# Graph network on one core: the eighth tile of each relation chunk is built on the engines instead of gathered

**Trace summary.** How to read it: one execution, slowest core, us unless ns; L and a number is a source line. 1 busy time by engine, 2 the same in 40 slices (tenths; PEclk the granted TensorE clock), 3 DMA queues, 4 the chain that set the end, 5 groups by cost and what they waited for, 6 DMA issues and landing times.

```text
span 9320.6 us, 175661 instructions
## 1 busy us (share of the span) xinstructions
PE 5650.2 (61%) x52500; PEld 4682.8 (50%) x52501; DVE 4882.8 (52%) x7675; ACT 2826.0 (30%) x3338; POOL 6852.0 (74%) x7245
## 2 busy tenths in 40 slices
PE   6888888888888888888888823332333222222222
PEld 5777777677777776666677622222222222222222
DVE  6777777677777776666777622222222232233332
ACT  3444444444444444444444311111111111111111
POOL 5777777677777776777777577777777677777776
PEclk9999999999999999999999955555555555555555
DMA  3333333233333333333333211111111111111111
GB/s 89 74 73 73 72 72 73 66 74 72 73 72 73 73 72 68 75 76 76 79 75 73 71 29 35 35 35 27 35 35 35 32 28 27 28 28 28 28 28 26
DMA packets 672263, 514.46 MB, mean 55 GB/s; under 512 B 315328, under 2 KB 468005, under 8 KB 671975
## 3 DMA queue, kind: packets, MB, share of 16 engines
q0 software_dynamic: 231360, 237.38, 13.6%
q1 hardware_dynamic: 401128, 243.21, 10.4%
q10 hardware_dynamic: 39648, 32.12, 1.0%
HBM read 477.83 MB, written 32.62 MB: 55 GB/s over the span
## 4 chain that ended last, share of the span: by engine, by line
POOL 51%; PE 21%; issue 21%; DVE 3%; DVEq 1%; ACT 1%; DMA 1%; POOLq 1%; ACTq 0%; SPq 0%
POOL gath L499 51%; PE found L729 11%; PE pre L739 3%; PE pre L712 2%; PE sums L720 2%; DVEq L360 1%; PE x_sums L720 1%; PE step_ps L839 1%; DMA gath<-msg_table,idx 0%; PE step_ps L781 0%; DVE mask L916 0%; DVE picked L923 0%; PE step_ps L799 0%; DVE hot L936 0%; PE step_ps L788 0%
## 5 line engine op out<-in xcount | busy, mean ns | idle before, releaser
L499 POOL DMA_INDIRECT gath<-msg_table,idx x4104 | 3896.0, 949 | 1416.4 <-issue 1305.2
L499 POOL DMA_INDIRECT gath<-rel_table,idx x3126 | 2953.2, 945 | 1032.6 <-issue 1031.1
L720 PE MATMUL sums<-m,hot 128*128 128x128 f32 x7840 | 1425.0, 339 | 2015.1 <-DVE m L1217 2007.1
L729 PEld LDWEIGHTS found<-b,mask 128*128 128x128 bf16 x22932 | 2237.2, 100 | 814.4 <-issue 534.2
L729 PE MATMUL found<-b,mask 128*128 128x256 bf16 (+1 forms) x22932 | 2536.7, 271 | 127.1 <-DVE picked L923 126.9
L720 PEld LDWEIGHTS sums<-m,hot 128*128 128x128 f32 x7840 | 1297.9, 251 | 2075.6 <-DVE m L1217 2031.2
L936 DVE TENSOR_TENSOR hot<-col_ps,dst_rel 128x1024 fp32r<-128x1024 f32 x980 | 1194.1, 1219 | 794.7 <-PE sums L720 772.7
L1217 DVE TENSOR_TENSOR m<-pre,m 128x512 fp32r<-128x512 f32 x392 | 270.8, 691 | 1643.1 <-ACT m L679 1642.5
L916 DVE TENSOR_TENSOR mask<-col_ps,row 128x1664 bf16<-128x1664 f32 x590 | 1108.9, 1880 | 0.0
L549 ACT ACTIVATE apart<-place,minus_place 128x1024 bf16<-128x1024 int16 x588 | 675.3, 1148 | 997.4 <-DMA place<-place_dram 835.2
L739 PE MATMUL pre<-w_e_diag,attr 128*128 (+1 forms) x1176 | 714.3, 692 | 428.8 <-issue 412.5
(11 more groups left out here) (120 smaller groups left out, 3162.1 us busy)
## 6 DMA issues: line engine op xcount, KB each, us to landing
place<-place_dram SPq DMA_DIRECT2D x588, 256.0 KB
gath<-msg_table,idx POOLq DMA_INDIRECT x4104
gath<-rel_table,idx POOLq DMA_INDIRECT x3126, 2.4
row<-row_dram SPq DMA_DIRECT2D x590, 64.0 KB
attr<-in_edge_attr SPq DMA_DIRECT2D x588, 64.0 KB
rel_table<-rel_buffer ACTq DMA_DIRECT2D x98, 256.0 KB
idx<-in_src SPq DMA_DIRECT2D x588, 4.0 KB
idx<-rel_sb SPq DMA_DIRECT2D x392, 4.0 KB
```

The source lines that it names most:

```text
L499: pool.indirect_dma_start(gath[:, b * TILES + u, :], None, table, bass.IndirectOffsetOnAxis(ap=idx[b][:, u:u + 1], axis=0)).then_inc(S["ga ...
L720: last = nc.tensor.matmul(to[:, 0:2 * D], hots[:, u, :], parts[:, u, :], start=u == 0, stop=u == TILES - 1)
L729: last = nc.tensor.matmul(found[:, 0:wins * D], mask[q][:, i, :], b3[:, k, CANDIDATES * i:CANDIDATES * i + wins, :].rearrange("p w d -> p ...
```

**Starting point.**

| what | value |
|---|---|
| time, median of three runs | 9321.51 us (9320.08 to 9322.05) |
| profiled execution | time 9322.71 us, span 9320.6 us, mean granted clock 0.758 |
| busy in the span | PE 61%, DVE 52%, ACT 30%, POOL 74% |
| chain that ended last | POOL 51%, PE 21%, issue 21% |
| indirect DMAs | 4104 from msg_table, 3126 from rel_table |
| hot (L936), lower half (L1217), rows copy (L675) | 1.219, 0.691, 0.601 us each |
| relation stretch 5450 to 5500 us | PE 11.55, DVE 13.55, ACT 6.04, POOL 37.81 us busy; clock 0.50 |
| message stretch 1950 to 1955 us | PE 4.57, DVE 3.04 us busy; clock 1.00 |
| one group's transposes and relation tables on PE | 5346.55 to about 5365.3 us |

**Computes.**

```python
# message layer, three times
m_in = jnp.concatenate([x[dst], x[src], edge_attr], axis=1)
m = jax.nn.relu(m_in @ msg_w[l] + msg_b[l])
agg = jax.ops.segment_sum(m, dst, num_segments=n)
x = jax.nn.relu(jnp.concatenate([x, agg], axis=1) @ upd_w[l] + upd_b[l])
...
# relation layer, twice
W = jnp.einsum('rb,bio->rio', coef, bases)
hproj = jnp.einsum('ni,rio->rno', h, W)
msgs = hproj[etype, src]
agg = jax.ops.segment_sum(msgs, dst, num_segments=h.shape[0])
h = agg + h @ wself + bias
...
x = _layernorm(x + _L0_gnn_ref(...)); x = _layernorm(x + _L1_gnn_ref(...))
```

**Change tried.** Relation rounds too fetch only 7 of 8 tiles. For the eighth, the masks and `find` of the message rounds now run on the node features h, which are kept in SBUF and split into three parts before each relation round. VectorE picks each edge's h row (`h_row`), TensorE transposes it, ScalarE copies it to SBUF, and TensorE multiplies it by all 8 relations' weights in one f32 matmul of 512 columns. VectorE multiplies the product by the mask of the edge's type and sums over the 8 relations into the chunk's buffer, from which it goes on as a fetched row would. In this kernel's order, TensorE does the find of the next chunk, the sums of this one, then transpose and typed matmul of the next one; VectorE picks before it builds the mask and the extra one-hots.

```diff
@@ -172,6 +172,13 @@
         row = [sb(f"row{q}", [P, P], F32) for q in range(2)]
         mask = [sb(f"mask{q}", [P, STEPS_HI, P], BF16) for q in range(2)]
         picked = sb("picked", [P, CANDIDATES, D], F32)
+        last_type = sb("last_type", [P, NCH], BF16)
+
+        is_type = places[:, :, :].rearrange("p q e -> p (q e)").bitcast(BF16)[:, 0:NCH * NR] \
+            .rearrange("p (c r) -> p c r", r=NR)
+        typed = apart[:, :, :].rearrange("p u e -> p (u e)").bitcast(F32).rearrange("p (r d) -> p r d", d=D)
+        x_hotT_f = x_hotT[:, :, :].rearrange("p u e -> p (u e)").bitcast(F32)
+        h_row, h_col = x_hotT_f[:, 0:D], x_hotT_f[0:D, D:D + P]
         lo_id = sb("lo_id", [P, STEPS_HI], I32)
         zeros = sb("zeros", [P, GROUP, D], F32)
         squares = a_rest
...
@@ -194,6 +201,8 @@
         ab_ps = [step_ps[s][:, 0:(b - a) * 2 * D].rearrange("p (w d) -> p w d", d=2 * D)
                  for s, (a, b) in enumerate(HALF)]
         rel_ps = [T_ps[0], T_ps[1], pre[0][:, :]]
+        h_col_ps = step_ps[0][0:D, 0:P]
+        typed_ps = pre[1][:, :].rearrange("p (r d) -> p r d", d=D)
 
 
         loaded = sem("loaded")
...
@@ -411,10 +427,11 @@
                 sp.dma_start(row[q][:, :], row_dram[ds(c, 1), :].to_broadcast([P, P])).then_inc(row_loaded[q], 16)
 
             def chunks(S, rnd, rows, following):
-                per, last = (FETCHED, MSG_LAST) if S is M else (TILES, LAST)
-
-                def gathered(i, b, tiles=per):
-                    sp.wait_ge(S["gathered"][b], 16 * (rnd * ((QUADS - 1) * per + last[b]) + per * i + tiles))
+                masked = (rnd if S is M else LAYERS + rnd) * NCH
+
+                def gathered(i, b, tiles=FETCHED):
+                    sp.wait_ge(S["gathered"][b],
+                               16 * (rnd * ((QUADS - 1) * FETCHED + LAST[b]) + FETCHED * i + tiles))
                     sp.sem_inc(S["rows_ready"], 1)
 
                 with sp.Fori(0, QUADS - 1) as i:
...
@@ -507,12 +524,12 @@
                     for b in range(BUFFERS):
                         gather(M, msg_table[l % 2], l, i, b, "z_done", FETCHED)
                 for b in range(BUFFERS):
-                    gather(M, msg_table[l % 2], l, QUADS - 1, b, "z_done", MSG_LAST[b])
+                    gather(M, msg_table[l % 2], l, QUADS - 1, b, "z_done", LAST[b])
             for r in range(RLAYERS):
                 pool.wait_ge(rel_stored, 16 * NW * (r + 1))
                 with pool.Fori(0, QUADS - 1) as i:
                     for b in range(BUFFERS):
-                        gather(R, rel_table[r % 2], r, i, b, "rows_taken")
+                        gather(R, rel_table[r % 2], r, i, b, "rows_taken", FETCHED)
                 for b in range(BUFFERS):
                     gather(R, rel_table[r % 2], r, QUADS - 1, b, "rows_taken", LAST[b])
 
...
@@ -646,7 +663,10 @@
 
             def split_rows(l):
 
-                act.wait_ge(msg_stored, 16 * NG * (l + 1))
+                if isinstance(l, int) and l >= LAYERS:
+                    act.wait_ge(h_kept, NG * (l - LAYERS + 1))
+                else:
+                    act.wait_ge(msg_stored, 16 * NG * (l + 1))
                 act.wait_ge(found_done, NCH * l + 1)
                 with act.Fori(0, NG) as j:
                     group = b_rows[:, ds(j * GROUP, GROUP), :]
...
@@ -665,18 +685,27 @@
             pipeline(act, LAYERS - 1, msg_ahead, msg_cycle,
                      steps=[norm_step, lambda j: rel_step(0, j, 0), lambda j: rel_step(0, j, 1)])
 
+            def copy_column(n):
+
+                act.wait_ge(h_turned, n + 1)
+                act.activation(h_col, h_col_ps, ACT.Copy).then_inc(h_col_copied, 1)
+
             def rel_ahead(n, m, q, c, win):
-                pass
+                if isinstance(c, int) and c == 0:
+                    copy_column(n)
 
             def rel_cycle(n, m, q, c, win):
-                rows = pre[q][:, :].rearrange("p (u d) -> p u d", d=D)
+                rows = pre[0][:, :].rearrange("p (u d) -> p u d", d=D)
                 act.wait_ge(R["rows_ready"], n + 1)
-                act.wait_ge(R["lo_done"], n + 1)
+                act.wait_ge(row_typed, n + 1)
+                act.wait_ge(R["lo_done"], n + 2)
                 act.activation(rows, gath[:, ds((c % BUFFERS) * TILES, TILES), :],
                                ACT.Copy).then_inc(R["rows_taken"], 1)
                 act.wait_ge(R["rows_taken"], n + BUFFERS + 1)
                 act.wait_ge(R["sums_done"], n + 1)
                 act.activation(m2[q][:, :, 0:D], rows, ACT.Copy).then_inc(R["hi_done"], 1)
+                if not (isinstance(c, int) and c == NCH - 1):
+                    copy_column(n + 1)
 
             def last_step(j):
                 t = act.snap(norms, min_val=0)
...
@@ -687,8 +716,10 @@
                 act.reg_add(norms, norms, 1)
 
             for r in range(RLAYERS - 1):
+                split_rows(LAYERS + r)
                 pipeline(act, r, rel_ahead, rel_cycle, ranges=False,
                          steps=[lambda j: rel_step(r + 1, j, 0), lambda j: rel_step(r + 1, j, 1)])
+            split_rows(LAYERS + RLAYERS - 1)
             pipeline(act, RLAYERS - 1, rel_ahead, rel_cycle, ranges=False, steps=[last_step])
 
 
...
@@ -732,15 +763,19 @@
                             start=i == 0 and k == 0, stop=i == STEPS_HI - 1 and k == 2)
                 return last
 
+            def find_row(n, q):
+
+                pe.wait_ge(mask_built, n + 1)
+                pe.wait_ge(found_taken, n + 1)
+                find(q, range(STEPS_HI)).then_inc(found_done, 1)
+
             def msg_ahead(l, n, m, q, c, win):
                 w0, w1 = win[0]
                 pe.wait_ge(M["attr_loaded"][q], 16 * (m + 1))
                 pe.wait_ge(M["lo_done"], n + 1)
                 nc.tensor.matmul(pre[q][:, :], attr[q][:, :],
                                  w_e_diag[:, ds(l, 1), :].rearrange("p a d -> p (a d)"), start=True, stop=False)
-                pe.wait_ge(mask_built, n + 1)
-                pe.wait_ge(found_taken, n + 1)
-                find(q, range(STEPS_HI)).then_inc(found_done, 1)
+                find_row(n, q)
                 with pe.If(w0 < w1):
                     with pe.Fori(w0, w1) as w:
                         k = pe.snap(visits_a, min_val=0)
...
@@ -765,9 +800,27 @@
                     sum_up(sums, hot[q], m2[q]).then_inc(S["sums_done"], 1)
                 return run
 
-            def rel_ahead(n, m, q, c, win):
+            def apply_types(r, n):
+
+                pe.wait_ge(found_picked, LAYERS * NCH + n + 1)
+                carry_wait(pe)
+                nc.tensor.transpose(h_col_ps, h_row, ident_f[:, :]).then_inc(h_turned, 1)
+                pe.wait_ge(h_col_copied, n + 1)
+                pe.wait_ge(typed_taken, n + 1)
+                nc.tensor.matmul(pre[1][:, :], h_col, w_rel[:, r, 0:NR * D], start=True, stop=True
+                                 ).then_inc(typed_done, 1)
+
+            def rel_ahead(r, n, m, q, c, win):
+                find_row(LAYERS * NCH + n, q)
+                if isinstance(c, int) and c == 0:
+                    apply_types(r, n)
+
+            def rel_cycle(r, n, m, q, c, win):
                 pe.wait_ge(R["hot_built"], n + 1)
                 carry_wait(pe)
+                sums_cycle(R, visits_r)(n, m, q, c, win)
+                if not (isinstance(c, int) and c == NCH - 1):
+                    apply_types(r, n + 1)
 
             def msg_tables(t, weights, staged=None):
 
...
@@ -875,9 +928,13 @@
                      settle=settled(pe, M, visits_b),
                      steps=[norm_step, lambda j: rel_step(0, j, 0), lambda j: rel_step(0, j, 1)])
             for r in range(RLAYERS - 1):
-                pipeline(pe, r, rel_ahead, sums_cycle(R, visits_r), settle=settled(pe, R, visits_r),
+                pe.wait_ge(split_lo, NG * (LAYERS + r + 1))
+                pipeline(pe, r, lambda *at: rel_ahead(r, *at), lambda *at: rel_cycle(r, *at),
+                         settle=settled(pe, R, visits_r),
                          steps=[lambda j: rel_step(r + 1, j, 0), lambda j: rel_step(r + 1, j, 1)])
-            pipeline(pe, RLAYERS - 1, rel_ahead, sums_cycle(R, visits_r))
+            pe.wait_ge(split_lo, NG * (LAYERS + RLAYERS))
+            pipeline(pe, RLAYERS - 1, lambda *at: rel_ahead(RLAYERS - 1, *at),
+                     lambda *at: rel_cycle(RLAYERS - 1, *at))
 
 
         @block.vector
...
@@ -917,18 +975,18 @@
                                         row[q][:, :].unsqueeze(1).to_broadcast([P, STEPS_HI, P]),
                                         ALU.is_equal).then_inc(mask_built, 1)
 
-            def pick(n, c):
+            def pick(n, c, to):
 
                 dve.wait_ge(found_done, n + 2)
                 nc.vector.tensor_tensor(picked[:, :, :], found[:, 0:CANDIDATES * D].rearrange("p (w d) -> p w d", d=D),
                                         picks[:, ds(c, 1), :].rearrange("p a w -> p (a w)").unsqueeze(2)
```

(82 more changed lines are left out.)

**Predicted.** Prediction: gathers bound relation chunks before; afterwards one chain through four engines, at a mean of 10.5 us a chunk, does. 9321 + 200 for the chunks + 130 for group steps and splits = about 9650 us, range 9380 to 9950.

**Outcome.** Run time went up by 6.1%.

The changed kernel takes 9886.61 us, median of four runs (9886.12 to 9888.93), against 9321.78 us before: ratio 1.0606, 95% interval 1.0593 to 1.0619. It is slower by 565 us, and nearly all of that lies in the two relation rounds, 11 us of it ahead of their first find. In the page after, the first lines are busy us, share of the span and instructions; then the granted clock in 40 slices, the chain that ended last, and two groups (busy, mean ns of one | idle before, releaser).

The account below looks back on a forecast made before the run.

Parts of the forecast that it names:

- a possible gain of 490 us: Relation chunks: 7 gathers instead of 8 give a floor of 8.75 us, 490 us over 392 chunks if all else stayed hidden.
- one chain over the engines: Relation chunks: new work is one chain through four engines, typed matmul, type mask and sum, older sum, pick, transpose, copy.
- A plain chunk at 8.3 us: Relation chunk without an extra window: find, VectorE part, pick, typed matmul, transpose and copy make about 8.3 us, under the floor.
- VectorE's part of the chain, put at 4.5 us: Plain relation chunk: find takes 4.18 us beside the VectorE part of some 4.5 us.
- one idle time of 3.68 us: Message rounds: this idle time sent the clock from 1.00 to 0.50; such a fall adds 3.4 us per extra-window chunk.
- An extra window at 8.8 us more: One relation chunk in four: one-hot behind pick and mask, about 5.4 us more, plus some 3.4 us from the fallen clock.
- Group steps at 110 to 170 us: Between relation chunks: tables and norms, until now hidden behind four fetched buffers, become exposed, an estimated 110 to 170 us.
- The splits at 20 to 30 us: The two splits of h into parts, before each relation round: add 20 to 30 us.

**Why the prediction was right, and where it was short.**

**The main cause.** The change took one gather of 1.25 us off each of 392 relation chunks, a possible gain of 490 us, and put in its place a chain over three engines (TensorE, VectorE, ScalarE) that takes longer than all the gathers of a chunk. Relation chunks took 10.0 us, set by 8 gathers; they now take 11.4 us, set by find, pick, transpose, copy, typed matmul and, behind it in TensorE's order, the next find. 1.4 us times 392 is 550 of the 565 us. That the gathers are out of it was measured: with all eight tiles fetched again beside the new work, the kernel took 9885.33 us against 9886.61.

**Direction and mechanism: right.** The forecast was 9650 us (9380 to 9950), slower with a chance of 0.81; the time is 9886.6, in the upper part of the range. The reason given, one chain over the engines, with the extra windows behind pick and mask in one chunk of four, and the clock falling in the wait, is what the trace shows. The prediction counted four engines; the chain that it lists runs over three.

**A plain chunk at 8.3 us: about right at full clock, wrong in the mean.** At full clock it is 8.0 us from find to find (median of 92 such chunks). The mean of all plain chunks is 9.3 us, because in 193 of 285 plain chunks the clock falls during find (5.84 us for the work of 4.18). I had forecast a fallen clock only for the chunks with an extra window. This mis-sized term, 1.0 us on three chunks of four or some 290 us, is the larger part of what puts the time 237 us above the forecast; the chunks with an extra window gave some 90 us back. The prediction let find run beside VectorE's part of the chain, put at 4.5 us. In the chunk shown in the section on the result that part takes 4.4 us, and pick waits only 0.38 us more for a find of 4.18; behind the next find, of 5.84 us, it waits 2.27 us. So a slow find lengthens the chain.

The forecast took the clock's fall from one idle time of 3.68 us in the message rounds. In the chunk in front of that slow find no idle time of TensorE is over 0.72 us, but three lie close together: sums, 0.41 us of waiting, transpose, 0.36, typed matmul, 0.72, find. The long waits aren't needed for it: with VectorE doing the extra windows first, which took most of them away, find was still slow in 192 of 285 plain chunks. With matmuls of no use in the idle times, find was slow in 20 chunks of 392 and the kernel took 9420.09 us, 467 us less. The Trainium skill, "TensorE: Matmul & The Clock Gate", section "A second HAM failure mode: psum-queue depth-cycling", tells of a kernel that cycles through PSUM banks and whose clock swings because TensorE idles briefly and often between groups of matmuls; the trace here agrees on the swings, with a granted clock of 0.71 over a find whose chunk had no idle time over 0.72 us in front of it. That PSUM has a part in it no run here shows.

**An extra window at 8.8 us more: about right.** Forecast 17.1 us for such a chunk, measured 16.2. TensorE idles 4.43 us, not over 5, and x_sums (1.85), sums (1.91) and the typed matmul (2.07) take nearly twice their time at full clock. With VectorE doing the extra window before pick and mask, such chunks took 11.9 us and the kernel 9447.59 us, 439 us less. This gain and that of the filled idle times don't add up: the new order, with matmuls of no use in the short idle times alone, gave 549 us, not 906. By my reading the low clock behind the long wait is counted in both; and without the matmuls in the long wait find was still slow in 87 chunks.

**Group steps at 110 to 170 us: right.** The 12 chunks with a step between took 251 us, where nine plain ones and three with an extra window would take 132: 119 us. **The splits at 20 to 30 us: too much.** In the first round the first find comes 11 us later than the first sums did before (5392.84 against 5381.72 us). At the border of the two rounds find waits 15.06 us for the last part of the split, but before the change TensorE stood there 14.22 us for its first sums. The two terms add up to 130 to 200 us in the prediction, and its sum took the lowest value, 130.

**What the prediction didn't see: a second chain right behind the first.** The mask is the one-hot of source rows by which find picks its node rows, 1.88 us on VectorE for each chunk. The prediction wrote the chain as if the typed matmul alone led back to find. In the full change that holds: in 283 of 284 plain chunks the mask is ready first, in most by 0.1 us, and find starts 0.45 to 0.72 us behind the typed matmul. But the next find also waits for its mask, and VectorE builds that only behind the pick, which waits for the find before. With the typed chain left out (and with it the weights of the eighth tile) find started 0.05 us behind the mask, and the kernel still took 9365.05 us, 10.1 us a chunk; with the mask moved ahead of the pick as well, 8848.64 us, 8.8 us a chunk, and the gathers bound again, at the same clock of 0.82. So neither find's 4.2 to 5.8 us nor the clock has to cost anything; a slow find hurts only inside such a ring. The timelines give no sign that the mask's place costs anything as long as the typed chain stands: with order and clock mended but the typed chain in place (9337.13 us) it was still the typed matmul that came last before find. The Trainium skill says of VectorE in "TensorE: Matmul & The Clock Gate", section "Architectural detail: the array is 16× 32×32, not 1× 128×128", that its queue is strictly first in, first out; moving the one mask instruction ahead of the pick, worth 516 us without the typed chain, agrees.

**Left open.** How the full change would run if both rings were cut (the typed chain a chunk further ahead, the mask before the pick) was not tried; moving the mask alone would put its 1.88 us into the typed ring, by my reading of the order, and no run shows it.

**What to carry to other kernels.**

Before moving work from a binding engine to idle ones, write down the rings, that is, the chains that lead back to where they began: what must end before the same instruction can start in the next round, through every engine, and also through the order of each engine's queue. An instruction that waits for another engine should stand behind everything that doesn't need its result, masks and one-hots for later rounds above all. A low busy share doesn't mean that there is room (VectorE was 29% busy in relation rounds before and 64% after, and a queue of waits still made it a link of the ring), and what matters is the mean period with the rare long rounds in it, not the plain one.

**What the runs showed of the hardware.**

The granted clock falls not only behind one long idle time. Short ones of 0.36 to 0.72 us, three in a row in the chunk before find, were followed by a find of 5.84 us in place of 4.18, at a granted clock of 0.71; and with most of the long waits taken away by the order of VectorE's work, find was still slow in 192 of 285 plain chunks. Adding 10 matmuls of 0.107 us into the short gaps, and 38 into the long one, raised the clock of a stretch of 1200 us from 0.80 to 0.97 and took the kernel from 9886.61 to 9420.09 us, 4.7% less, though each chunk had more work. And a clock of 0.82 cost nothing at all where TensorE was in no ring and the gathers bound, at 8848.64 us.

A gather of one tile by GpSimd took 945 ns and 0.30 us between two, 1.25 us, in the kernel before, in the changed one, and with the eighth tile fetched beside all the new work.
